# Layer 1 of a graph convolution: three of seven block sums moved between the products that count the edges

**Profiler page.** How to read it: one execution, slowest core, us unless ns; L and a number is a source line. 1 busy time by engine, 2 the same in 40 slices (tenths; PEclk the granted TensorE clock), 3 DMA queues, 4 the chain that set the end, 5 groups by cost and what they waited for, 6 DMA issues and landing times.

```text
span 1755.0 us, 24986 instructions
## 1 busy us (share of the span) xinstructions
PE 1505.0 (86%) x9602; PEld 941.1 (54%) x9602; DVE 772.4 (44%) x2381; ACT 539.5 (31%) x761; POOL 937.8 (53%) x963
## 2 busy tenths in 40 slices
PE   1466579999987899999999999978999989998995
PEld 1345454444434565556565665644666556665663
DVE  8999942122464666657657665711000011001101
ACT  1455520001143555556556554610000000000000
POOL 6600000000017777777777777744777577757755
PEclk9986579999988999999999999998999999999997
DMA  4311345235344555656556555655555556554631
GB/s 129 110 76 76 151 169 224 76 128 215 115 165 163 190 190 170 223 173 220 193 170 243 188 192 183 226 178 206 204 204 203 192 187 226 204 192 160 236 135 48
DMA packets 70223, 304.14 MB, mean 173 GB/s; under 512 B 20692, under 2 KB 26558, under 8 KB 55892
## 3 DMA queue, kind: packets, MB, share of 16 engines
q1 hardware_dynamic: 39668, 240.09, 35.5%
q0 software_dynamic: 30432, 62.39, 13.0%
HBM read 175.46 MB, written 126.94 MB: 172 GB/s over the span
## 4 chain that ended last, share of the span: by engine, by line
PE 67%; DVE 11%; POOL 8%; DMA 7%; issue 5%; ACT 2%; POOLq 0%; DVEq 0%; SPq 0%; ACTq 0%
PE ps L1288 31%; PE ps L1172 12%; PE ps L1309 8%; DVE hot_mem L1565 7%; PE ps L1260 5%; POOL acc L750 4%; POOL node_id L750 3%; DMA acc<-table_rel,edges 3%; DMA node_id<-table_rel,edges 3%; PE ps L1202 2%; PE ps L1347 2%; PE ps L1333 2%; ACT blocks L912 1%; PE ps L1174 1%; PE ps L1094 1%
## 5 line engine op out<-in xcount | busy, mean ns | idle before, releaser
L750 POOL DMA_INDIRECT node_id<-table_rel,edges x453 | 438.8, 969 | 582.5 <-DMA table_rel<-node_id 425.1
L750 POOL DMA_INDIRECT acc<-table_rel,edges x453 | 441.0, 974 | 184.8 <-issue 135.5
L1288 PE MATMUL ps<-blocks,raw 128*128 128x512 f16 x1350 | 407.3, 380 | 0.0
L1288 PE MATMUL ps<-blocks,dinv 128*128 128x512 f16 x1200 | 388.4, 387 | 13.3 <-issue 13.3
L912 ACT ACTIVATE blocks<-ps 128x800 f16<-128x800 f32 x384 | 317.4, 838 | 214.8 <-PE ps L1260 213.0
L1309 PEld LDWEIGHTS ps<-raw,node_id 128*128 128x128 f32 x1026 | 191.9, 193 | 97.8 <-issue 33.3
L1309 PEld LDWEIGHTS ps<-raw,acc 128*128 128x128 f32 x996 | 186.9, 195 | 103.9 <-issue 46.0
L1288 PE MATMUL ps<-blocks,edges 128*128 128x512 f16 x600 | 232.0, 387 | 0.0
L1805 DVE TENSOR_SCALAR hot_mem<-cell_h,rel_cols 128x400 f16<-128x400 f16 x768 | 227.0, 336 | 0.0
L1802 DVE TENSOR_SCALAR hot_mem<-cell_h,rel_cols 128x128 f16<-128x128 f16 x768 | 166.1, 272 | 133.0 <-PE ps L1260 130.7
L1260 PE MATMUL ps<-hot_mem 128*128 128x400 f16 x768 | 192.9, 337 | 19.4 <-ACT blocks L912 16.5
(11 more groups left out here) (177 smaller groups left out, 1203.3 us busy)
## 6 DMA issues: line engine op xcount, KB each, us to landing
rcounts<-blocks SPq DMA_DIRECT2D x48, 1600.0 KB
blocks<-rcounts SPq DMA_DIRECT2D x48, 1600.0 KB, 7.3
blocks<-counts SPq DMA_DIRECT2D x9, 3200.0 KB, 10.5
counts<-blocks SPq DMA_DIRECT2D x6, 3200.0 KB, 9.1
table_rel<-node_id SPq DMA_DIRECT2D x50, 256.0 KB, 2.1
table_rel<-xn SPq DMA_DIRECT2D x50, 256.0 KB, 2.1
node_id<-table_rel,edges POOLq DMA_INDIRECT x453
acc<-table_rel,edges POOLq DMA_INDIRECT x453
```

The lines of the kernel that those rows point to most:

```text
L750: nc.gpsimd.indirect_dma_start(got[m % GATHERS][:, j, :], None, tables_rel[layer - 2], bass.IndirectOffsetOnAxis(ap=row_i[:, first + j:fir ...
L1288: last = nc.tensor.matmul(ps[:, bank, 0:2 * HCOLS], part, half_pairs[u % 2][:, :, t * HCOLS:(t + 1) * HCOLS], start=(k == 0), stop=(k == T ...
```

**Timings so far.**

| | before |
|---|---|
| time, median of 3 runs | 1758.58 us (1758.06 to 1759.7) |
| the profiled execution's own time | 1757.12 us |
| span in its profile | 1755.0 us |
| TensorE busy | 1505.0 us, 86% of the span |
| VectorE busy | 772.4 us, 44% |
| ScalarE busy | 539.5 us, 31% |
| GpSimd busy | 937.8 us, 53% |
| mean granted TensorE clock, share of full speed | 0.946 |

**Task.**

```python
def gcn_conv(x, src, dst, W, b):
    h = x @ W
    s, d = concat([src, arange(n)]), concat([dst, arange(n)])
    deg = segment_sum(ones(s.shape), d)
    dinv = rsqrt(maximum(deg, 1.0))
    return segment_sum(h[s] * (dinv[s] * dinv[d])[:, None], d) + b

h = leaky_relu(gcn_conv(x, src, dst, W1, b1), 0.2)
g = gcn_conv(h, src, dst, W2, b2) * sigmoid(ctx @ Wg + bg) + ctx @ Wb
x = layernorm(x + g)
agg = lambda x, W: segment_sum(einsum('nd,rde->rne', x, W)[rel, src], dst)
y = relu(agg(x, w1) + x @ sl1 + b1)
y = relu(agg(y, w2) + y @ sl2 + b2)
out = layernorm(x + y)
```

**Patch.** Blocks 2, 3 and 4 of layer 1 are summed by TensorE in the 16 pairs that follow the counting of each, four or five products behind each pair's 16, from the buffer in which they were counted; ScalarE copies each sum from PSUM to SBUF. The counting of block b into a buffer waits until block b - 2 is summed, where that one is summed early. The preparation of x runs once in two pairs instead of four. Behind the counting, VectorE ends the three early blocks, and TensorE sums blocks 6, 5, 0 and 1, of which 0 and 1 are loaded; layer 2 takes the blocks in the order 1, 0, 2, ..., 6. A declaration of one semaphore is shown, and some context is left out.

```diff
@@ -24,7 +24,10 @@
 PARTS = 3
 
 
-BLOCK_ORDER = ((NBLK - 1, NBLK - 2, *range(NBLK - 2)), (*reversed(range(NBLK - 2)), NBLK - 2, NBLK - 1))
+EARLY_SUMS = 3
+BLOCK_ORDER = ((2, 3, 4, NBLK - 1, NBLK - 2, 0, 1), (1, 0, *range(2, NBLK)))
+BLOCK_BUFFER = ((0, 1, 0, 0, 1, 0, 1), (1, 0, *(b % 2 + 1 - 2 * (b % 2) for b in range(2, NBLK))))
+FEATURES_AFTER = {3: (0, 1), 4: (2, 3), 5: (4,), 6: (5,)}
...
-        block_summed, block_read = sem("block_summed"), sem("block_read")
+        block_summed, block_read, early_copied = sem("block_summed"), sem("block_read"), sem("early_copied")
...
@@ -394,10 +397,10 @@
 
 
         sum_block = [b for order in BLOCK_ORDER for b in order]
-        sum_buffer = [i % 2 if i < NBLK else (i + 1) % 2 for i in range(2 * NBLK)]
-        RESIDENT = (0, 1, NBLK, NBLK + 1)
+        sum_buffer = [u for buffers in BLOCK_BUFFER for u in buffers]
+        RESIDENT = (*range(EARLY_SUMS + 2), NBLK, NBLK + 1)
         loads_until = [len([j for j in range(i + 1) if sum_buffer[j] == sum_buffer[i] and j not in RESIDENT]) for i in range(2 * NBLK)]
-        assert all(sum_buffer[i] == sum_block[i] % 2 for i in range(2))
+        assert all(sum_buffer[i] == sum_block[i] % 2 for i in range(EARLY_SUMS + 2)) and NBLK == 7
 
         normed_until, fast_rows = [], []
         for b in BLOCK_ORDER[1]:
@@ -481,6 +484,15 @@
         STARTS_AT, KEYS_AT, RELS_AT, FAULTS_AT, FLAG_AT = {1: 0, 2: 2, 3: 8}, {1: 4, 2: 14, 3: 19}, 26, 21, 24
         KEYS_TURNED, RELS_TURNED = {1: 5, 2: 15, 3: 20}, 28
         GATE_AT, ROOTS_AT, DIAG_AT, TURN_AT = 20, 21, 30, 32
+
+        def early_products(h):
+
+            n, both = TILES * PARTS + 1, []
+            for i in range(EARLY_SUMS):
+                at, pairs = h - block_pairs(sum_block[i]) - 1, UNIT_BLOCK // 2
+                if 0 <= at < pairs:
+                    both += [(i, k) for k in range(n * at // pairs, n * (at + 1) // pairs)]
+            return both
 
         def key_events_at(h):
             at = []
@@ -647,7 +659,7 @@
             def rest_of(slow):
                 if not slow:
                     blocks_stored(sp)
-                    for i in range(2, NBLK):
+                    for i in range(EARLY_SUMS + 2, NBLK):
                         load_block(i)
                     for s in range(XG + 3):
                         if NBLK + 2 + s < 2 * NBLK:
@@ -799,10 +811,17 @@
                 b, at = 2 * h // UNIT_BLOCK, 2 * h % UNIT_BLOCK * PAIR * CH
                 if b >= 2 and at == 0:
                     act.wait_ge(counts_stored[b % 2], 16 * (b // 2))
+                    if b - 2 in BLOCK_ORDER[0][:EARLY_SUMS]:
+                        act.wait_ge(block_summed, BLOCK_ORDER[0].index(b - 2) + 1)
                 act.wait_ge(unit_counted, h + 1)
                 nc.scalar.activation(block_of(b)[:, :, at:at + 2 * PAIR * CH].rearrange("p t (u n) -> p t u n", u=2),
                                      ps[:, 2 * (h % 2):2 * (h % 2) + 2, 0:CELLS].rearrange("p u (n t) -> p t u n", t=TILES), ACT.Copy)\
                     .then_inc(units_copied, 1)
+
+            def copy_early(i):
+                b = sum_block[i]
+                act.wait_ge(block_summed, i + 1)
+                nc.scalar.activation(acc[:, b * BANK:(b + 1) * BANK], ps[:, DEG_BANK + i % 2, 0:BANK], ACT.Copy).then_inc(early_copied, 1)
 
             def copy_x(g):
                 n = block_width(g)
@@ -835,13 +854,16 @@
                     act.wait_ge(degrees_ready, 1)
                     nc.scalar.activation(dinv_col[:, :, :], degrees[:, :, :], ACT.Sqrt, bias=ones[:, 0:1]).then_inc(degrees_sqrt, 1)
                 for g in range(XG):
-                    if h == TURN_AT + 1 + 4 * g:
+                    if h == TURN_AT + 1 + 2 * g:
                         copy_x(g)
                         copy_dinv(g)
-                    if h == TURN_AT + 4 + 4 * g:
+                    if h == TURN_AT + 4 + 2 * g:
                         high_part(g)
-                    if h == TURN_AT + 6 + 4 * g:
+                    if h == TURN_AT + 6 + 2 * g:
                         mid_part(g)
+                for i in range(EARLY_SUMS):
+                    if h == block_pairs(sum_block[i]) + 1 + UNIT_BLOCK // 2:
+                        copy_early(i)
                 if h:
                     evacuate_units(h - 1)
             evacuate_units(PAIRS - 1)
@@ -1095,6 +1117,21 @@
                                             tin[:, t * P:(t + 1) * P], layer_w[layer][:, :], start=True, stop=True)
                 last.then_inc(feat_done, 1)
 
+            def early_product(i, k):
+                b = sum_block[i]
+                n, total = block_width(b), ps[:, DEG_BANK + i % 2, 0:block_width(b)]
+                if k == 0:
+                    pe.wait_ge(units_copied, block_pairs(b))
+                    if i >= 2:
+                        pe.wait_ge(early_copied, i - 1)
+                if k == TILES * PARTS:
+                    nc.tensor.matmul(total, layer_self[0][:, :], tin[:, b * BANK:b * BANK + n], start=False, stop=True).then_inc(block_summed, 1)
+                    return
+                t, c = k // PARTS, k % PARTS
+                if i == 0 and t % 4 == 0 and c == 0:
+                    pe.wait_ge(low_ready, t // 4 + 1)
+                nc.tensor.matmul(total, parts[:, c, t, :], buffer_of(i)[:, t * n:(t + 1) * n], start=(k == 0), stop=False)
+
             for h in range(PAIRS):
                 for e in key_events_at(h):
                     turn_keys(e)
@@ -1103,15 +1140,17 @@
                 if h == FLAG_AT:
                     sum_faults()
                 for g in range(XG):
-                    if h == TURN_AT + 4 * g:
+                    if h == TURN_AT + 2 * g:
                         turn_x(g)
                         spread_dinv(g)
-                    if h == TURN_AT + 3 + 4 * g:
+                    if h == TURN_AT + 3 + 2 * g:
                         pe.wait_ge(scaled, g + 1)
                         if g >= 2:
                             pe.wait_ge(rest_ready, g - 1)
                         find_features(g)
                 count_pair(h)
+                for i, k in early_products(h):
+                    early_product(i, k)
             pe.wait_ge(units_copied, PAIRS)
             pe.wait_ge(low_ready, XG)
 
@@ -1156,7 +1195,9 @@
                     layer, b = i // NBLK, sum_block[i]
                     n = block_width(b)
                     total = ps[:, DEG_BANK + i % 2, 0:n]
-                    if i >= 2:
+                    if i < EARLY_SUMS + 2:
+                        pe.wait_ge(early_copied, i - 1)
+                    else:
                         pe.wait_ge(block_read, i - 1)
                     if i not in RESIDENT:
                         pe.wait_ge(counts_loaded[sum_buffer[i]], 16 * loads_until[i])
@@ -1203,12 +1244,12 @@
                                          wr1[:, 4 * h:4 * h + 4, :].rearrange("p r f -> p (r f)"), start=True, stop=True).then_inc(product_done, 1)
 
                 def gcn_layers():
-                    for i in range(NBLK):
+                    for i in range(EARLY_SUMS, NBLK):
                         sum_counts(i)
-                        if i:
-                            second_features(i - 1)
-                        if i < CH // 2:
-                            for c in (2 * i, 2 * i + 1):
+                        for s in FEATURES_AFTER[i]:
+                            second_features(s)
+                        if i - EARLY_SUMS < CH // 2:
+                            for c in (2 * (i - EARLY_SUMS), 2 * (i - EARLY_SUMS) + 1):
                                 if c >= 2:
                                     pe.wait_ge(edges_copied, c - 1)
                                 turn_edges(c, WIN_BANK + c % 2)
@@ -1621,13 +1662,13 @@
                 if h == FLAG_AT + 1:
                     find_flag()
                 for g in range(XG):
-                    if h == DIAG_AT + 4 * g:
+                    if h == DIAG_AT + 2 * g:
                         make_diag(g)
-                    if h == TURN_AT + 2 + 4 * g:
+                    if h == TURN_AT + 2 + 2 * g:
                         scale_x(g)
-                    if h == TURN_AT + 5 + 4 * g:
+                    if h == TURN_AT + 5 + 2 * g:
                         rest_part_of(g)
-                    if h == TURN_AT + 7 + 4 * g:
+                    if h == TURN_AT + 7 + 2 * g:
                         low_part_of(g)
                 pair_hots(h)
             dve.wait_ge(mode_ready, 1)
@@ -1723,18 +1764,27 @@
                     dve.wait_ge(block_summed, i + 1)
                     (second_layer_end if layer else first_layer_end)(ps[:, DEG_BANK + i % 2, 0:n], cut).then_inc(block_read, 1)
 
+                def end_early(i):
+                    cut = slice(sum_block[i] * BANK, (sum_block[i] + 1) * BANK)
+                    dve.wait_ge(early_copied, i + 1)
+                    first_layer_end(acc[:, cut], cut).then_inc(block_read, 1)
+
                 def gcn_layers():
```

(18 more changed lines are left out.)

**Forecast.** Layer 1 was taken as bound by TensorE, the counting by VectorE. About 51 us saved less 11 us of costs gave a 40 us gain: 1718 us, between 1708 and 1734, with chance 0.94 of faster by over 0.2%.

**Outcome.** Run time went down by 3.0%.

| | before | after |
|---|---|---|
| time, median | 1758.88 us (1756.63 to 1760.69, 8 runs) | 1705.82 us (1701.69 to 1710.18, 8 runs) |
| ratio, 95% interval | | 0.9698 (0.9685 to 0.9711) |
| the profiled execution's own time | 1757.12 us | 1708.57 us |
| its span | 1755.0 us | 1706.6 us |
| TensorE busy | 1505.0 us | 1489.8 us |

The kernel is 53.1 us faster by the medians of this timing; timed again later beside the experiments it took 1701.40 us against 1759.99 us, a ratio of 0.9682 (0.9665 to 0.9699).

The account below looks back on a forecast made before the run.

Parts of the forecast that it names:

- The term for layer 1: Layer 1: three blocks leave TensorE's path, 3 x 16.19 us and three self products of 1.02 us, about 51 us saved.
- the features, the reloads and the start of layer 2 stay as they were: Around layer 1: features between blocks, reloads ahead of need and layer 2's start were claimed unchanged by the change.
- the granted clock rises with the early products: Counting: TensorE, at clock 0.50 before, then nearly always busy, should be granted the full clock.
- The way to a slower kernel: Counting: clock stays 0.50 through 48 pairs, 2.87 us each, 60 us added against 51 saved, near 1771 us; slower: 0.04.
- the 11 us set against the gain: Whole kernel: costs of overlap, self products and crowding, taken from the 51 us to leave a net gain of 40 us.
- 5 us for imperfect overlap: Counting: 0.1 us allowed for each of 48 pairs, where TensorE's 1.61 us just meets VectorE's 1.62 us.
- 3 us for their self products: Counting: the early sums' self products, now run there, were allowed 3 us.
- a pair's price on TensorE: Counting: 4.75 added products, 1.03 us at full clock, beside 0.58 us of counting, 1.61 us a pair.
- 2 to 4 us for the crowding of the preparation: Preparation of x: same VectorE work in half as many pairs, VectorE already busy 37.34 of 40 us, may cost waits.
- The range: Whole kernel: between 1708 and 1734 us around a predicted 1718 us.

**Why the prediction was wrong.**

**The main cause of the outcome.** Three blocks' sums, 51.2 us of TensorE's path in layer 1 (115.09 us before, 63.87 us after, between the starts of layers 1 and 2), went into time in which TensorE had been waiting for VectorE, and they cost nothing there. Two comparisons show it. With the sums early and x prepared every four pairs as before, layer 1 started at 237.80 us, against 238.14 us without early sums. With x prepared every two pairs, 90.29 us passed from the same step of the preparation to the start of layer 1 with early sums, and 90.37 us without. The denser preparation adds some 2 us: alone it let layer 1 start 2.9 us earlier, and 2.1 us are left in the kernel after. The sum, 53.3 us at the start of layer 2, agrees with the 53.1 us of the medians.

**What was right.** The term for layer 1: 3 x 16.19 us and three self products of 1.02 us, about 51 us, measured 51.2 us. (By its starts a self product is 0.86 us long, which gives 51.15 us.) That the features, the reloads and the start of layer 2 stay as they were: no new wait appears there. That the granted clock rises with the early products: from 0.50 to 1.00 between 170 and 230 us, and 0.53 with the products left out. The way to a slower kernel, a clock that stays at 0.50, did not come: the first pair with early products took 2.32 us and the second 2.00 us, yet VectorE stayed busy for 20.00 of the 20 us from 150 to 170 us.

**What was wrong: the 11 us set against the gain.** Measured, they are a gain of about 2 us.

First, 5 us for imperfect overlap of the early products and 3 us for their self products; measured, nothing (the 90.29 us against 90.37 us above). The allowance came from a pair's price on TensorE of 0.58 + 1.03 = 1.61 us, "just the 1.62 us of VectorE", where any friction would show. But 0.58 us is the length of a group of 16 products, to the end of the last one; the next group starts 0.42 us after the first. By starts, a pair costs 0.42 us and 4.75 x 0.216 us, 1.45 us, and leaves 0.17 us of every 1.62 us. The self product, 0.86 us by starts, comes once in 16 pairs, and the room of the pairs around it and the ring of one-hot buffers, two pairs deep, take it up: the one-hot operations go on at 12.97 us for sixteen across the blocks. The Trainium skill says in "TensorE: Matmul & The Clock Gate", section "Step-by-step: what each phase is for", that the drain of one product overlaps the fill of the next, so that a stream is priced by the gap and not by the latency; the trace agrees, with 0.42 us against 0.58 us. The Trainium skill gives on the same page, section "Wait — 56ns, not 53.3ns?", about 25 ns as the least time from start to start of small products; the trace agrees, with 0.42 us over 16, 26 ns.

That the limit is really there, and counts pair by pair, was shown by packing the same products into eight pairs of each 16: 2.47 us a pair once the clock was up, VectorE waiting for TensorE, and layer 1 24.7 us later. The change as made stays just under it.

Second, 2 to 4 us for the crowding of the preparation. Alone, the denser preparation made layer 1 start 2.9 us earlier and the kernel 0.9979 (0.9966 to 0.9993) of before. VectorE's busy 37.34 of 40 us had been read as no room; the 2.7 us that it was idle were the waits of the preparation itself. With a group in four pairs, the scaling of x waited 2.5 us in all for ScalarE's copy of the degrees' roots, which waits for TensorE; with one in two pairs it waited 0.4 us. The wait goes with the length of the two products that spread a group's roots. In the kernel before it was 0.99 us behind a group's 1.91 us and nothing behind another's 1.02 us; with the denser preparation the first group took 1.87 us and the other full groups 1.02 us, one such product 668 ns in the mean against 836 ns. From 122 to 136 us the granted clock was then 1.00, against 0.79 before. That the clock is what shortens these products, and so the wait, fits the numbers, but was not tested by itself. With early sums and x prepared every four pairs the wait was 2.5 us again, so it is not the early sums that shorten it.

The range failed with these terms: its best end, 1708 us, is a gain of 50.6 us over 1758.6 us. That is layer 1's 51 us with hardly a cost in the counting, and no room for a gain there.

**What to carry to other kernels.**

Price work that is to fill another engine's waits by the distance from start to start, not by the lengths in the trace, and compare it with the pace of the engine that sets the stage, step by step: here 1.45 us went unseen under 1.62 us, while 2.47 us in half of the steps cost 24.7 us. When filler fits by starts, charge no allowance for friction that no row shows. An engine that is nearly always busy may still gain from packing, if its few idle moments are waits of the very work that is packed.

**What the runs showed of the hardware.**

How much the first step of a burst costs: in the kernel with the same products packed into eight pairs of each 16, the three bursts began with pairs of 4.45, 4.35 and 4.12 us, against 2.47 us in the mean later. Ahead of the second and third burst TensorE had waited 0.79 to 1.47 us ahead of each pair but the first two, and from 178 to 193 us, the stretch in which the second burst began, the granted clock was 0.66, against 1.00 from 193 to 206 us. With the products spread over all 16 pairs this is paid once, with pairs of 2.32 and 2.00 us at the first block, and VectorE did not wait for it. And with 74 of 75 products left out, a self product took 1.85 us from start to start (175.77 to 177.62 us), against 0.86 us with all products and the clock at 1.00: here it cost more than under the full load, and VectorE waited 0.32 us for it.

The kernel after varies more than the one before: its executions lay 8.5 us and 8.6 us apart in its two timings, those of the kernel before 4.1 us and 3.9 us beside them. In two profiled executions with spans of 1706.6 and 1697.5 us, layer 2 starts at 299.94 and 299.81 us, and at 451 us, behind layer 2, they are still 0.12 us apart. So the 9 us between them arose in the relational layers, which the change does not touch. The early sums are not what makes them vary: the kernel before with only the denser preparation spread over 9.2 us in 10 runs. The cause was not found.
